# A three-stream decoder layer on one core: the experts' down-projection in three passes over high and low parts, and zero-padded keys and queries placed by transfers

### Which function is being tuned?

```python
# self-attention, then x = layernorm(x + o)
scores = jnp.where(causal, jnp.einsum('bhqk,bhsk->bhqs', q, k) * scale, -jnp.inf)
attn_out = jnp.einsum('bhqs,bhsk->bhqk', jax.nn.softmax(scores, axis=-1), v)
...
# retention over ctx, then x = layernorm(x + r)
q, k = _xpos(q, downscale=False), _xpos(k, downscale=True)
sim = jnp.einsum('bhnd,bhsd->bhns', q, k) * _decay_mask(L, H)[None]
ret = jnp.einsum('bhns,bhsd->bhnd', sim, v)
...
# experts, then x = layernorm(x + out)
gates = jax.nn.sigmoid(jnp.einsum('nd,ed->ne', xt, expert_sel))
sel_val, sel_idx = jax.lax.top_k(gates, N_HEADS)
gate_full = jnp.zeros_like(gates).at[jnp.arange(N)[:, None], sel_idx].set(sel_val)
scores = jax.nn.relu(jnp.einsum('nd,edf->nef', xt, keys)) * gate_full[:, :, None]
out = jnp.einsum('nef,efv->nv', scores, values)
```

### What does the change do?

Gated rows and values are each split into a high part (a copy to fp32r) and a low part (what is left), and the down-projection becomes three fp32r matmuls in place of one in fp32. ScalarE makes the high part of each block, GpSimd the low part, in the same places of their programs as the fillings of TensorE and VectorE; the buffers of gated rows go from four to two of each kind. The heads are put in another order inside each group of 32 rows (weights are permuted on the way in, the tables and the rotation follow), so that a head's rows lie at every fourth partition. Four transfers on ScalarE's queue then fill k_exp for a whole tile and four more fill q2_exp for pairs 1 to 3; zeros are written once at the start, and GpSimd still multiplies out pair 0 of q2_exp. The products of the position turn share two buffers, and the values are split once in the first turn.

```diff
@@ TensorE
             def from_experts(g, k):
                 if k == 0:
                     pe.wait_ge(yT_set, g + 1)
-                pe.wait_ge(hid_set, 16 * g + k + 1)
-                mm(Y[:, :], vals_sb[:, k, :], hidden[k % 4][:, :],
-                   start=(k == 0), stop=(k == BLOCKS - 1)).then_inc(pe_y, 1)
+                pe.wait_ge(lo_set, 16 * g + k + 1)
+                hi, lo = vals_hi[:, k * P:(k + 1) * P], vals_lo[:, k * P:(k + 1) * P]
+                mm(Y[:, :], hi, hid_hi[k % 2][:, :], start=(k == 0), stop=False)
+                mm(Y[:, :], hi, hid_lo[k % 2][:, :], start=False, stop=False)
+                mm(Y[:, :], lo, hid_hi[k % 2][:, :], start=False, stop=(k == BLOCKS - 1)).then_inc(pe_y, 1)
...
-                        wait_apart(pe, consts_in, 16, q2_exp_set, 4 * t + p + 1)
-                    if a is not None:
-                        wait_apart(pe, consts_in, 16, k_exp_set, 4 * a + p + 1)
+                        if p == 0:
+                            wait_apart(pe, consts_in, 16, q2_exp_set, t + 1)
+                        else:
+                            wait_apart(pe, consts_in, 16, q2_exp_in, 64 * t + 64)
+                    if a is not None:
+                        wait_apart(pe, consts_in, 16, k_exp_in, 64 * a + 64)
@@ ScalarE
+            def spread(src, dst, pairs, done):
+                for j in range(4):
+                    nc.scalar.dma_start(dst[j:P:4, pairs, j, :],
+                                        src[j:P:4, :].rearrange("p (c t) -> p c t", t=P)[:, pairs, :]
+                                        ).then_inc(done, 16)
...
+            def high_part(g, k):
+                act.wait_ge(hid_set, 16 * g + k + 1)
+                after(act, pe_y, 16 * g + k - 1)
+                run(hid_hi[k % 2][:, :], hidden[k % 2][:, :], ACT.Copy).then_inc(hi_set, 1)
...
                     run(kT[:, :], B4[:, 2, :], ACT.Copy).then_inc(kT_set, 1)
+                    after(act, pe_pair, 4 * a)
+                    act.wait_ge(kT_set, a + 1)
+                    spread(kT, k_exp, slice(0, PAIRS), k_exp_in)
...
+                if t is not None:
+                    act.wait_ge(q2_set, t + 1)
+                    spread(q2T, q2_exp, slice(1, PAIRS), q2_exp_in)
+
+                fill("joint", "late")
...
                         run(probs[1][:, :], probs[1][:, :], ACT.Exp, scale=SCALE).then_inc(exp_set, 1)
+                    fill(f"pair{p}", "one")
                     if r is not None and p > 0:
                         sums_out(p - 1)
+                    fill(f"pair{p}", "two")
                     if a is not None:
                         for n in range(2):
                             act.wait_ge(pe_probsT, 8 * a + 2 * p + n + 1)
...
                         run(gatesT[:, :], M[:, 0:P], ACT.Copy).then_inc(gatesT_set, 1)
+                    fill(f"pair{p}", "three")
@@ VectorE
-                after(dve, pe_y, 16 * g + k - 3)
-                v.scalar_tensor_tensor(out=hidden[k % 4][:, :], in0=HB[k % 2][:, :], scalar=0.0,
+                after(dve, lo_set, 16 * g + k - 1)
+                v.scalar_tensor_tensor(out=hidden[k % 2][:, :], in0=HB[k % 2][:, :], scalar=0.0,
                                        in1=gate_bc[:, k, :], op0=ALU.max, op1=ALU.mult).then_inc(hid_set, 1)
@@ GpSimd
-            def expand(src, p, dst, done):
-                heads = src[:, p * P:(p + 1) * P].rearrange("p (a t) -> p a t", a=1).broadcast_to([P, 4, P])
-                pick = head_pick.rearrange("p (a t) -> p a t", t=1).broadcast_to([P, 4, P])
-                gp.tensor_tensor(dst[:, p, :, :], heads, pick, ALU.mult).then_inc(done, 1)
+            def low_part(g, k):
+                pool.wait_ge(hi_set, 16 * g + k + 1)
+                after(pool, pe_y, 16 * g + k - 1)
+                gp.tensor_tensor(hid_lo[k % 2][:, :], hidden[k % 2][:, :], hid_hi[k % 2][:, :].bitcast(f32),
+                                 ALU.subtract).then_inc(lo_set, 1)
...
                 for p in range(PAIRS):
+                    if g is not None and p == 1:
+                        if e is not None:
+                            pool.wait_ge(h_set[2], e + 1)
+                        pool.wait_ge(x2_set, 4 * g + 4)
                     if a is not None:
                         for n in range(2):
                             pool.wait_ge(max_set, 8 * a + 2 * p + n + 1)
                             ...
                             gp.tensor_tensor(s, s, top, ALU.subtract).then_inc(shifted, 1)
-                    if t is not None and p + 1 < PAIRS:
-                        expand(q2T, p + 1, q2_exp, q2_exp_set)
-                    if a is not None and p + 2 < PAIRS:
-                        expand(kT, p + 2, k_exp, k_exp_set)
+                    fill(f"pair{p}", "one")
                     if g is not None and p == 1:
                         gp.tensor_copy(x2c_tok[:, :, :], x2_tok[:, :, :]).then_inc(x2c_set, 1)
+                    fill(f"pair{p}", "two")
...
+                    fill(f"pair{p}", "three")
```

More of the change, by code:

```diff
@@ L77, in decoder_layer @@
         keys_hi, keys_lo = sb("keys_hi", [P, E * F], f32r), sb("keys_lo", [P, E * F], f32r)
-        vals_sb = sb("vals_sb", [P, BLOCKS, P])
+        vals_hi, vals_lo = sb("vals_hi", [P, BLOCKS * P], f32r), sb("vals_lo", [P, BLOCKS * P], f32r)
         gb, gb_neg = sb("gb", [P, 1]), sb("gb_neg", [P, 1])
@@ L98, in decoder_layer @@
         x1b_tok = sb("x1b_tok", [P, PAIRS, D])
-        k2c, k2s, q2c, q2s = sb("k2c", [P, TOK]), sb("k2s", [P, TOK]), sb("q2c", [P, TOK]), sb("q2s", [P, TOK])
+        turn_c, turn_s = sb("turn_c", [P, TOK]), sb("turn_s", [P, TOK])
         k2T, q2T = sb("k2T", [P, TOK]), sb("q2T", [P, TOK])
@@ L118, in decoder_layer @@
         gate_bc = sb("gate_bc", [P, BLOCKS, TOK])
-        hidden = [sb(f"hidden{n}", [P, TOK]) for n in range(4)]
+        hidden = [sb(f"hidden{n}", [P, TOK]) for n in range(2)]
+        hid_hi = [sb(f"hid_hi{n}", [P, TOK], f32r) for n in range(2)]
+        hid_lo = [sb(f"hid_lo{n}", [P, TOK], f32r) for n in range(2)]
         yT, out_tok = sb("yT", [P, TOK]), sb("out_tok", [P, PAIRS, D])
@@ L140, in decoder_layer @@
             "consts_in", "w_in", "w2_in", "experts_in", "bias_in"))
-        zeros_set, pads_set = sem("zeros_set"), sem("pads_set")
+        zeros_set, pads_set, wide_zeros = sem("zeros_set"), sem("pads_set"), sem("wide_zeros")
         gb_set, w_rot, w_mean = sem("gb_set"), sem("w_rot"), sem("w_mean")
@@ L144, in decoder_layer @@
         pe_k, pe_q, kT_set, qT_set = (sem(n) for n in ("pe_k", "pe_q", "kT_set", "qT_set"))
-        pe_v, v_set, k_exp_set = sem("pe_v"), sem("v_set"), sem("k_exp_set")
+        pe_v, v_set, k_exp_in = sem("pe_v"), sem("v_set"), sem("k_exp_in")
         pe_pair, masked, max_set, shifted, exp_set, sum_set, pe_probsT, probsT_set = (sem(n) for n in (
@@ L152, in decoder_layer @@
             "x1b_set", "pe_k2", "k2_set", "pe_q2", "q2_set"))
-        k2_mul, q2_mul, q2_exp_set, pe_v2, v2_set = (sem(n) for n in (
-            "k2_mul", "q2_mul", "q2_exp_set", "pe_v2", "v2_set"))
+        k2_mul, q2_mul, q2_exp_set, q2_exp_in, pe_v2, v2_set = (sem(n) for n in (
+            "k2_mul", "q2_mul", "q2_exp_set", "q2_exp_in", "pe_v2", "v2_set"))
         pe_gate, sw_exp, gsum_set, sw_log, sw_inv, gate_set = (sem(n) for n in (
@@ L166, in decoder_layer @@
         keys_split, x2T_split = sem("keys_split"), sem("x2T_split")
+        hi_set, lo_set = sem("hi_set"), sem("lo_set")
         x2c_set, pe_hid, hid_set, pe_y, yT_set, pe_ytok = (sem(n) for n in (
@@ L228, in _ @@
             sp.dma_start(gate_bc[:, 0:E * F // TOK, :].rearrange("p b t -> p (b t)"), keys_T).then_inc(experts_in, 16)
-            sp.dma_start(vals_sb[:, :, :], values_T).then_inc(experts_in, 16)
+            sp.dma_start(gate_bc[:, E * F // TOK:2 * E * F // TOK, :].rearrange("p b t -> p (b t)"),
+                         values_T.rearrange("p b d -> p (b d)")).then_inc(experts_in, 16)
             def turn(a, t, f, g, e, more_x=True, more_c=True):
@@ L309, in hidden_of @@
                     pe.wait_ge(x2T_split, 2 * g + 2)
-                    pe.wait_ge(keys_split, 2)
+                    pe.wait_ge(keys_split, 4)
                     pe.wait_ge(experts_in, 16 * 2)
@@ L529, in _ @@
             act.wait_ge(pads_set, 2)
+            act.wait_ge(wide_zeros, 2)
             def values_out(bank, pad, done, swap):
@@ L552, in norm_apply, with fill @@
                         bias=shift[n][:, c:c + 1]).then_inc(done, 1)
+            def high_part(g, k):
+                act.wait_ge(hid_set, 16 * g + k + 1)
+                after(act, pe_y, 16 * g + k - 1)
+                run(hid_hi[k % 2][:, :], hidden[k % 2][:, :], ACT.Copy).then_inc(hi_set, 1)
             def turn(a, t, f, g, e):
                 r = a if a is not None else (t + 1 if t is not None else None)
+                def fill(part_, step):
+                    if g is not None:
+                        for k in blocks_at(part_, step):
```

(75 more changed lines are left out.)

### What does the profiler show before the change?

The page is one execution under the profiler, slowest core; times in us unless marked ns, Lnnn a source line. Parts: engine busy times, 40 slices in busy tenths (PEclk is TensorE's granted clock), DMA queues, the critical chain, the costliest instruction groups (busy, mean ns, idle before and its releaser), DMA issues.

```text
span 1004.7 us, 24374 instructions
## 1 busy us (share of the span) xinstructions
PE 884.5 (88%) x9104; PEld 545.8 (54%) x9104; DVE 694.8 (69%) x1674; ACT 471.5 (47%) x1091; POOL 401.6 (40%) x374
## 2 busy tenths in 40 slices
PE   3657668999999999999999999999999999998875
PEld 1334455665665556565656565656556565554543
DVE  2545465878777786868787877868687968864343
ACT  2333455454545465555545454645565454533201
POOL 3234444534443444344444434444444444431000
PEclk9976878999999999999999999999999999999899
DMA  5010106355361809072543617090715335263571
GB/s 185 1 32 2 32 2 135 69 106 108 67 136 35 176 11 199 13 152 59 115 97 73 128 44 167 13 198 10 161 51 124 88 84 107 53 128 79 113 146 45
DMA packets 59474, 89.01 MB, mean 89 GB/s; under 512 B 3376, under 2 KB 22064, under 8 KB 59184
## 3 DMA queue, kind: packets, MB, share of 16 engines
q1 hardware_dynamic: 59440, 88.54, 40.0%
HBM read 83.28 MB, written 5.24 MB: 88 GB/s over the span
## 4 chain that ended last, share of the span: by engine, by line
PE 31%; issue 28%; POOL 22%; ACT 6%; DVE 6%; DMA 5%; SPq 1%; POOLq 0%; DVEq 0%; ACTq 0%
POOL probs L889 10%; PE expert_sum L322 5%; POOL q_exp L856 5%; DMA gate_bc<-gate_rows 4%; PE four L485 2%; POOL k_exp L856 2%; POOL q2T L878 2%; PE third L403 2%; DVE row_max L781 2%; DVE probs L777 2%; ACT probs L616 2%; PE hid L314 2%; POOL x1b_tok L905 1%; PE four L284 1%; PE four L432 1%
## 5 line engine op out<-in xcount | busy, mean ns | idle before, releaser
L322 PE MATMUL expert_sum<-hidden,vals_sb 128*128 128x512 f32 x512 | 262.2, 594 | 0.0
L889 POOL TENSOR_TENSOR probs<-probs,row_max 128x512 f32<-128x512 f32 x128 | 133.5, 1043 | 312.1 <-DVE row_max L781 312.1
L709 DVE SCALAR_TENSOR_TENSOR hidden<-hid,gate_bc 128x512 f32<-128x512 f32 x256 | 174.8, 684 | 95.8 <-PE hid L316 62.2
L314 PE MATMUL hid<-x2T_hi,keys_hi 128*128 128x512 f32 x256 | 151.4, 591 | 11.9 <-DVE hidden L709 10.7
L610 ACT ACTIVATE probs<-probs 128x512 f32<-128x512 f32 x64 | 40.4, 632 | 240.9 <-POOL probs L889 240.9
L485 PE MATMUL four<-const,probs 128*128 128x128 f32 x512 | 89.8, 308 | 48.7 <-DVE simT L785 19.9
L777 DVE TENSOR_TENSOR probs<-four,const 128x512 f32<-128x512 f32 x128 | 87.6, 684 | 56.2 <-PE four L367 40.0
L322 PEld LDWEIGHTS expert_sum<-hidden,vals_sb 128*128 128x128 f32 x512 | 96.7, 189 | 22.8 <-issue 1.0
L485 PEld LDWEIGHTS four<-const,probs 128*128 128x128 f32 x512 | 60.0, 152 | 80.4 <-ACT probs L616 31.0
L316 PE MATMUL hid<-x2T_hi,keys_lo 128*128 128x512 f32 x256 | 101.1, 395 | 0.0
L315 PE MATMUL hid<-x2T_lo,keys_hi 128*128 128x512 f32 x256 | 100.5, 392 | 0.0
(11 more groups left out here) (114 smaller groups left out, 1426.6 us busy)
## 6 DMA issues: line engine op xcount, KB each, us to landing
gate_bc<-gate_rows SPq DMA_DIRECT2D x32, 1024.0 KB, 16.2
gate_bc<-gate_rows SPq DMA_DIRECT2D x64, 256.0 KB, 4.6
gate_bc<-gate_rows SPq DMA_DIRECT2D x32, 512.0 KB, 8.7
xT<-in_x_T SPq DMA_DIRECT2D x16, 256.0 KB, 17.3
cT<-in_ctx_T SPq DMA_DIRECT2D x16, 256.0 KB, 11.0
x_tok<-in_x SPq DMA_DIRECT2D x16, 256.0 KB, 11.3
out<-out_tok SPq DMA_DIRECT2D x16, 256.0 KB, 2.3
gate_bc<-in_keys_T SPq DMA_DIRECT2D x1, 1024.0 KB, 9.5
```

Source lines behind the costliest of these rows:

```text
L314: mm(HB[k % 2][:, :], hi, x2T_hi[:, :], start=True, stop=False)
L322: mm(Y[:, :], vals_sb[:, k, :], hidden[k % 4][:, :], start=(k == 0), stop=(k == BLOCKS - 1)).then_inc(pe_y, 1)
L709: v.scalar_tensor_tensor(out=hidden[k % 4][:, :], in0=HB[k % 2][:, :], scalar=0.0, in1=gate_bc[:, k, :], op0=ALU.max, op1=ALU.mult).then_i ...
L889: gp.tensor_tensor(s, s, top, ALU.subtract).then_inc(shifted, 1)
```

### How long did it take before?

| | before |
|---|---|
| time, median of 3 runs | 1005.29 us (1003.73 to 1005.9) |
| profiled execution: its time, its span | 1006.52 us, 1004.7 us |
| TensorE (PE) busy | 884.5 us, 88% |
| VectorE (DVE) busy | 694.8 us, 69% |
| ScalarE (ACT) busy | 471.5 us, 47% |
| GpSimd (POOL) busy | 401.6 us, 40% |
| chain that ended last | PE 31%, issue 28%, POOL 22%, ACT 6%, DVE 6%, DMA 5% |
| mean granted TensorE clock, share of full | 0.965 |

### Faster or slower?

Change in run time: +13.9%.

The changed kernel takes 1144.72 us (median of 4 runs, 1142.2 to 1146.33) against 1005.18 us: a ratio of 1.139, 95% interval 1.136 to 1.141. It is 139.5 us slower, and outside the range of the forecast. Its profiled execution spans 1143.4 us at a mean granted clock of 0.934.

What follows compares the result with a forecast made beforehand. It took the softmax chain and ScalarE, without slack in pair 1, to set much of the pace: about 4.0 us a turn lost, 1.5 gained, net +2.5 over 16 turns, +40 us, 1045 us, range 998 to 1075.

Steps and rivals of the forecast that it cites:

- The gain on TensorE: Down-projection: fp32 product costs 0.86 us, three fp32r passes 0.69; 0.17 us a block, 2.7 a turn, 1.5 counted.
- ScalarE's copy of block "two" ahead of probsT: Pair 1, ScalarE: waiting for VectorE's block, this copy delays the probsT copies 2.1 us, handed on to the norms.
- The low part ahead of pair 2's subtraction: GpSimd: block "three" comes after the norms, its low part before pair 2's subtraction: 0.60 + 1.27 us more.
- The transfers taken as free: GpSimd's multiplications, which go to transfers, were said to hold up little; no cost was named for the transfers.

### Why the forecast had the side right and the size wrong

The forecast was +40 us; measured were +139.5 us. Removing one piece after another from the changed kernel divides this. With the three passes alone, without any splitting of the gated rows and without transfers, the kernel took 996.8 us, 9 us less than before. With ScalarE's copies of the high parts added (and two buffers in place of four, for which engines waited in the last turns alone, 14.3 us in all) it took 1065.8 us (+69). With GpSimd's low parts as well, 1097.8 us (+32). With the transfers as well, the full change, 1144.7 us (+47). The main cause is the splitting of the gated rows, 101 us of it, two thirds of that in ScalarE's copies: they and the low parts stand, in programs of fixed order, ahead of work for which TensorE waits.

Over its 16 turns (a turn is one joint part and the four pairs) the forecast had 34 us for ScalarE's copies, 30 us for the low parts, nothing for the transfers and a gain of 24 us on TensorE. Measured were 69, 32, 47 and 9. So of the 99 us that it missed, 47 are the transfers taken as free, 35 the copies costed at one place only, 15 the gain and 2 the low parts. Two steps failed: taking the transfers as free, and costing the copies at one place.

- **The gain on TensorE.** The forecast took 0.17 us a block, 2.7 us a turn, from starts of matmuls, and counted 1.5 us of it. The price was right: in the changed kernel the three passes start 0.23 us apart. But the turn fell by 0.76 us only with the passes alone (55.03 to 54.27 us). In pair 0, for one, the transposes of the probabilities then wait 0.23 us for VectorE, which they didn't before, and still 0.46 us for the exponential. This term was twice too large.
- **ScalarE's copy of block "two" ahead of probsT.** The forecast charged 2.1 us a turn for it: in pair 1 the copy waits for a block that VectorE makes behind its norm statistics, and holds up the copies to probsT and the norms. The mechanism was right, the place too narrow and the price there too high. Against the kernel with the passes alone, the copies cost 1.07 us in the joint part, 1.69, 0.34, 0.65 and 1.26 us in pairs 0 to 3: 5.0 us a turn. The place that the forecast named shows in pairs 1 and 2, where the next scores waited 0.53 us for probsT and the transposes of x2_tok 1.56 us instead of 0.93: 1.0 us in all, half of what was charged. The other 4.0 us are places that it didn't cost. VectorE's statistics stand ahead of block "two" in pair 0 too, and there the next scores waited 1.62 us for probsT, where they waited for nothing. The copy of block "three" delays inv_wide at the end of pair 3 (1.18 us of waiting in place of 0.42), and the copy of the joint part's first block the activations on which the retention's queries wait (0.81 us). One place was costed where every place had to be.
- **The low part ahead of pair 2's subtraction.** The forecast said 1.87 us, the copy of the same block included, for which the low part waits. With the low part alone taken out, which also frees the subtraction from waiting for that copy, pair 2 went from 12.57 to 10.58 us, 1.99 us, and no other stretch of the turn moved by more than 0.03 us. Here the forecast was near.
- **The transfers taken as free.** The forecast named only GpSimd's multiplications that go, and nothing for what comes: the largest single miss. With the transfers alone the kernel took 1038.3 us, 33 us more than before: each issue holds ScalarE's queue for 0.62 us, four in a row for 2.6 us, in the joint part ahead of the norm for which TensorE waits (+1.77 us a turn). On top of the split they cost 47 us: 1.5 us a turn in the joint part, some 24 us, and most of the rest, about 17 us, by the clock.
- **The clock.** Not foreseen. In the profiled execution of the changed kernel TensorE's granted clock fell within pair 2 in 9 of the 12 steady turns (the fourth to the fifteenth), from 2.4 to 1.2 GHz for a part of the pair; the pair then took 14.3 to 16.4 us in place of 12.75. Summed over those turns this is about 18 us. In one such turn TensorE had stood idle twice within the pair ahead of the fall, for 1.74 and 0.48 us. But in a turn in which the clock held it had stood idle as long, 1.75 and 0.46 us, so these waits alone don't decide it. With the split but no transfers, with waits of 1.53 and 0.47 us there, the clock fell in one turn of 12. Why the one kernel loses the clock and the other mostly keeps it was not settled.

GpSimd has time: it is busy for 54% of the span, and ScalarE for 53%. So their mean load doesn't explain it. But a better place isn't simply found either. With the low part of each pair's block "three" moved behind the next pair's subtractions the kernel took 1202.1 us, since TensorE's product then waited up to 3.8 us for it. That ScalarE's copies cost by their place is read from the trace; no kernel moved them. Between hidden rows and product there are now three engines in a row, 0.68 us on VectorE, 0.63 us on ScalarE and 1.28 us on GpSimd, where VectorE alone stood before; and each of these engines also carries a link of the softmax chain. An arrangement that keeps both chains unharmed, for example with more fillings between hidden rows and product, was not tried.

In the Trainium skill, the page "Perfetto Trace Analysis", section "Tensor Engine Instruction (MATMUL, LD_WEIGHTS)", calls the execution FIFOs of ScalarE, VectorE and GpSimd strict. The trace agrees: with the high parts copied and the low parts left out, ScalarE stands idle for 2.01 us at a high part that isn't ready, with the copies to probsT behind it.

### What carries over to other kernels?

When work is moved to an engine with idle time, walk its program from end to end and ask, at each place where an operation goes in, what it waits for and who waits for what stands behind it; a cost found in one place can be there in all places of the same kind, as here in all five stretches of the turn (0.34 to 1.69 us each). A saving on the busiest engine is worth only what the next chain lets through: here 0.76 of 2.7 us a turn. And a transfer between buffers is not free for the engine that issues it: count the issue, 0.62 us each here, as work on that engine's program.

### What did the runs show of the hardware?

The keys' transfers, 64 KB each, landed after a median of 6.2 us from ScalarE's queue and after 15.7 us from SyncE's, where they stood behind 4 MB of gate rows issued just before; so it mattered which queue they were issued on. For the queries' transfers, 48 KB each and issued 9 us and more after the keys', it made no difference: 8.3 us from ScalarE's queue and 8.1 us from SyncE's. In the Trainium skill, the page "DMA: Bandwidth & Descriptors", section "Issuing engines are not separate DMA queues", says that starting transfers from several engines "will only save the time on the sequencer it takes to initiate the DMA, which is usually small relative to the DMA itself". The runs differ from the first half: for the keys the choice of queue changed the time to landing too, which more than doubled. On the second half the trace agrees, with 0.62 us of issue to 6.2 us until landing; yet this small time, four times in a row, is what cost 33 us, as it lay on ScalarE's way to a norm for which TensorE waits.
